# Content-dependent 3x3 filter: one spreading product a group, no join of the stores, and the store of a strip in two parts

**Profile.** One profiled execution on the slowest core, in us unless ns is written; L12 is line 12 of the kernel. 1 busy time (PEld: TensorE's weight loads), 2 busy tenths in 40 slices (PEclk: granted clock), 3 DMA queues, 4 the chain that ended last, 5 costly groups with the idle time before them and its releaser, 6 DMA issues. The chain is left out here.

```text
span 2423.1 us, 50555 instructions
## 1 busy us (share of the span) xinstructions
PE 2232.9 (92%) x16832; PEld 1804.3 (74%) x16832; DVE 1493.4 (62%) x2651; ACT 1002.2 (41%) x2145; POOL 1253.5 (52%) x1133
## 2 busy tenths in 40 slices
PE   8999999999898889899989888879988897998997
PEld 4555555555798889745579888879988887998987
DVE  1334355343887677525388667767876775876876
ACT  1222222222354455422245444545544553554554
POOL 1000699969398622279029849425987721322322
PEclk9999999999899999999999999999999998999999
DMA  9999999999999999999989999998999998999996
GB/s 388 356 344 343 364 365 375 359 375 346 246 392 374 333 385 360 394 382 357 341 260 391 371 323 369 388 371 296 363 397 337 355 361 287 383 371 372 365 367 277
DMA packets 235541, 859.39 MB, mean 355 GB/s; under 512 B 20416, under 2 KB 29632, under 8 KB 170816
## 3 DMA queue, kind: packets, MB, share of 16 engines
q1 hardware_dynamic: 114112, 420.88, 48.6%
q0 software_dynamic: 40832, 292.04, 30.8%
q10 hardware_dynamic: 80384, 143.68, 18.5%
HBM read 564.49 MB, written 292.03 MB: 353 GB/s over the span
## 5 line engine op out<-in xcount | busy, mean ns | idle before, releaser
L511 PE MATMUL bank<-band,shared 128*128 128x140 f32 x9728 | 1375.9, 293 | 52.2 <-ACT out_rows L613 46.5
L511 PEld LDWEIGHTS bank<-band,shared 128*128 128x128 f32 x9728 | 1252.4, 195 | 58.8 <-ACT out_rows L613 26.5
L613 ACT COPY out_rows<-bank 128x420 f32<-128x420 f32 (+1 forms) x1792 | 806.9, 466 | 771.3 <-PE bank L511 584.8
L762 DVE STREAM_TRANSPOSE shared<-x_rows 128x768 f32<-128x768 f32 (+1 forms) x896 | 795.5, 888 | 0.2 <-issue 0.2
L749 DVE TENSOR_TENSOR band<-bank,const_sb 128x420 f32<-128x420 f32 x768 | 443.0, 577 | 380.8 <-PE bank L496 367.2
L931 POOL TENSOR_TENSOR out_rows<-out_rows 128x504 f32<-128x504 f32 x248 | 316.5, 1277 | 582.2 <-ACT out_rows L613 574.6
L404 PE MATMUL bank<-x_rows,comp_sb 128*64 128x512 f32 x2048 | 499.7, 609 | 13.2 <-DMA x_rows<-x 12.7
L496 PE MATMUL bank<-kw_strip,spread_sb 128*128 128x126 bf16 (+3 forms) x2688 | 310.0, 223 | 101.6 <-DMA kw_strip<-coefs 84.5
L569 ACT COPY shared<-bank 128x512 f32<-128x512 f32 x256 | 149.5, 585 | 598.5 <-PE bank L404 580.7
L870 POOL TENSOR_TENSOR norm<-norm,const_sb 128x16 f32<-128x16 f32 (+3 forms) x128 | 373.1, 2915 | 7.4
L418 PEld LDWEIGHTS bank<-gen_sb,shared 128*128 128x128 f32 x2048 | 250.2, 191 | 165.1 <-issue 145.4
(11 more groups left out here) (49 smaller groups left out, 795.1 us busy)
## 6 DMA issues: line engine op xcount, KB each, us to landing
x_rows<-x SPq DMA_DIRECT2D x256, 1024.0 KB, 8.0
out<-out_rows POOLq DMA_DIRECT2D x120, 2048.0 KB, 14.3
x_rows<-x SPq DMA_DIRECT2D x256, 512.0 KB, 16.8
x_rows<-x ACTq DMA_DIRECT2D x256, 512.0 KB, 14.1
kw_strip<-coefs SPq DMA_DIRECT2D x120, 80.0 KB
planes<-map_rows ACTq DMA_DIRECT2D x96, 96.0 KB, 6.6
out<-out_rows POOLq DMA_DIRECT2D x4, 2304.0 KB, 13.4
out<-out_rows POOLq DMA_DIRECT2D x4, 1792.0 KB, 14.2
```

What stands on the lines that cost most here:

```text
L511: last = nc.tensor.matmul(o[:, :, b * ZC:b * ZC + cols], turned[r][:, b, c * P:(c + 1) * P], band[r][:, b, :, 0:cols], start=True, stop=Tr ...
L613: nc.scalar.copy(out_rows[buf][:, c, :, t * GROUP_COLS:t * GROUP_COLS + cols], blend_ps[(2 * (j * GROUPS + t) + c) % OUT_BANKS][:, 0:OR * ...
L762: nc.vector.transpose(turned[(j * GROUPS + t) % RING][:, 0:n].rearrange("p b c -> p (b c)"), bass.AP(x_rows[j % SLOTS], PAD + t * GROUP_CO ...
```

**Timings so far.**

- time, median of 3: 2421.74 us (2418.47 to 2422.53)
- profiled execution: 2424.92 us, span 2423.1 us
- TensorE busy: 2232.9 us (92%)
- VectorE busy: 1493.4 us (62%)
- ScalarE busy: 1002.2 us (41%)
- GpSimd busy: 1253.5 us (52%)
- DMA: 859.39 MB in 235541 packets, 355 GB/s

**Reference program.**

```python
B, C, H, W = (4, 256, 256, 256)            # fp32
compressed = einsum('bchw,oc->bohw', x, w_comp)                 # 256 -> 64 channels
logits = conv3x3(compressed, w_gen, 'SAME') + b_gen             # 9 maps
kw = softmax(logits, axis=1).reshape(B, H, W, 3, 3) * hamming2d
kw = kw / (kw.sum(axis=(-1, -2), keepdims=True) + 1e-08)        # 9 coefficients a pixel
xp = pad(x, 1, mode='reflect')
agg = sum(xp[:, :, i:i+H, j:j+W] * kw[i*3+j][:, None] for i in range(3) for j in range(3))
return x + (x - agg)
```

**Modification.** The planes of coefficients are stored in an order that turns with the image row's number mod 3, so that one matrix serves all ten rows of a strip, and a group takes one spreading product instead of three. For this the store of a chunk of coefficients is cut by row number mod 3, and each part in up to two transfers. The join at the end of an image goes; ScalarE waits for the stores and additions of the image before by their counts. A strip's store becomes two transfers: rows 4 and up are issued before the addition of the right-hand columns, rows up to 4 after it.

```diff
@@ constants
-            for phase in range(K):
+            for turn in range(K):
                 for part in range(PARTS):
-                    spread[part * KK + (r - phase + 2) % K * K + s % K, phase, r * IC + s] = 1
+                    spread[(r + turn + 1) % K * KK + part * K + s % K, turn, r * IC + s] = 1
@@ store_rows
-        lo = 1 if is_first(m, j) else 0
-        hi = SR + 1 if is_last(m, j) else SR
+        lo = SR // 2 if part else 1 if is_first(m, j) else 0
+        hi = SR // 2 if not part else SR + 1 if is_last(m, j) else SR
@@ spread (TensorE)
-            for phase in range(K):
-
-                rows = len(range(phase, OR, K))
-                src = bass.AP(kw[j % KW_BUFS], phase * KW_PITCH + t * GROUP_COLS,
-                              [[OR * KW_PITCH, P], [ZC, len(blocks)], [K * KW_PITCH, rows], [1, cols]])
-                dst = bass.AP(o, phase * ZC, [[512, P], [OR * ZC, len(blocks)], [K * ZC, rows], [1, cols]])
-                last = nc.tensor.matmul(dst, spread_sb[:, phase, :], src,
-                                        start=True, stop=True, skip_group_check=True)
+            src = bass.AP(kw[j % KW_BUFS], t * GROUP_COLS,
+                          [[OR * KW_PITCH, P], [ZC, len(blocks)], [KW_PITCH, OR], [1, cols]])
+            dst = bass.AP(o, 0, [[512, P], [OR * ZC, len(blocks)], [ZC, OR], [1, cols]])
+            last = nc.tensor.matmul(dst, spread_sb[:, j * SR % K, :], src,
+                                    start=True, stop=True, skip_group_check=True)
@@ collect (ScalarE)
-            if t == 0 and not (in_first(m) and j < OUT_BUFS):
-                act.wait_ge(stored[buf], 16 * (img * STORES_OF[buf] + m * (LOOP_STRIPS // OUT_BUFS) + j // OUT_BUFS))
-            if is_first(m, j):
-                if t == 0:
-                    act.wait_ge(carried, CARRIES_BEFORE + img * CARRIES)
-            elif not (in_first(m) and j < OUT_BUFS) and t in (0, HALF_GROUPS):
+            reused = img > 0 or not in_first(m) or j >= OUT_BUFS
+            if t == 0 and reused:
+                act.wait_ge(stored[buf], STORE_PARTS * 16 * (img * STORES_OF[buf] + m * (LOOP_STRIPS // OUT_BUFS) + j // OUT_BUFS))
+            if reused and t in (0, HALF_GROUPS):
                 part = int(t > 0)
-                act.wait_ge(carried, CARRIES_BEFORE + img * CARRIES + m * (2 * LOOP_STRIPS) + (2 * (j - OUT_BUFS) + part + 1))
+                if not in_first(m) or j >= OUT_BUFS:
+                    act.wait_ge(carried, CARRIES_BEFORE + img * CARRIES + m * (2 * LOOP_STRIPS) + (2 * (j - OUT_BUFS) + part + 1))
+                elif j == (STRIPS - 2) % OUT_BUFS:
+                    act.wait_ge(carried, CARRIES_BEFORE + (img - 1) * CARRIES + (2 * (STRIPS - 2) + part + 1))
@@ chunk (GpSimd): store of the coefficients
-            nc.gpsimd.dma_start(
-                coefs[bass.ds(img, 1)].rearrange("n q h w -> h (n q) w")[ht * P:(ht + 1) * P, :, w0:w0 + cols],
-                pieces[:, :, 0:cols]).then_inc(coefs_stored, 16)
-            yield
+            for rows in COEF_ROWS:
+                turn = (ht * P + rows.start) % K
+                mine = pieces[rows, :, 0:cols]
+                dst = coefs[bass.ds(img, 1)].rearrange("n q h w -> (n h) q w")[
+                    ht * P + rows.start:ht * P + rows.stop:rows.step, :, w0:w0 + cols]
+                for i, end, to in ((0, K - turn, turn), (K - turn, K, 0)):
+                    if i < end:
+                        nc.gpsimd.dma_start(dst[:, to * KK:(to + end - i) * KK], mine[:, i * KK:end * KK])\
+                            .then_inc(coefs_stored, 16)
+                yield
@@ blend (GpSimd)
-            store_rows(nc.gpsimd, img, 0, 0)
+            for part in range(STORE_PARTS):
+                store_rows(nc.gpsimd, img, 0, 0, part)
             for s in range(1, STRIPS):
                 carry_rows(img, s, 0)
                 next(steps, None)
                 next(steps, None)
+                pool.wait_ge(collected, COLLECTS_BEFORE + 2 * group(img, s + 1))
+                store_rows(nc.gpsimd, img, *divmod(s, LOOP_STRIPS), 1)
                 carry_rows(img, s, 1)
                 pool.wait_ge(carried, CARRIES_BEFORE + img * CARRIES + 2 * s)
-                store_rows(nc.gpsimd, img, *divmod(s, LOOP_STRIPS))
+                store_rows(nc.gpsimd, img, *divmod(s, LOOP_STRIPS), 0)
                 next(steps, None)
             for _ in steps:
                 pass
-
-            for b in range(OUT_BUFS):
-                pool.wait_ge(stored[b], 16 * STORES_OF[b] * (img + 1))
-            nc.gpsimd.tensor_tensor(spare[:], spare[:], numbers[:, 0:1], ALU.mult).then_inc(carried, 1)
```

More of the change, by code:

```diff
@@ L82 @@
 HALF_GROUPS = 3
-CARRIES = 2 * (STRIPS - 1) + 1
+CARRIES = 2 * (STRIPS - 1)
+STORE_PARTS = 2
 CHUNK_COLS = [9 * ZC, W - 9 * ZC]
@@ L88 @@
 CHUNKS = (H // P) * len(CHUNK_COLS)
+WHOLE_ROWS = P // K * K
+COEF_ROWS = [slice(a, WHOLE_ROWS, K) for a in range(K)] + [slice(a, a + 1, 1) for a in range(WHOLE_ROWS, P)]
+COEF_STORES = [sum(1 + (0 < (ht * P + rows.start) % K) for rows in COEF_ROWS) for ht in range(H // P)]
 assert STRIPS == TILES and STRIPS % SLOTS == 0 and QROWS * IC == Q and 0 < LAST_COLS <= ZC
@@ L166, in build @@
     primer = sb("primer", [P, 32])
-    spare = sb("spare", [P, 1])
     at = 0
@@ L232, in group, with coef_stores @@
         return img * IMAGE_GROUPS + s * GROUPS + t
+    def coef_stores(chunks):
+        return sum(COEF_STORES[n % CHUNKS // len(CHUNK_COLS)] for n in range(chunks))
     def cols_of(t):
@@ L293, in in_first, with store_rows @@
         return isinstance(m, int) and m == 0
-    def store_rows(queue, img, m, j):
-        lo = 1 if is_first(m, j) else 0
-        hi = SR + 1 if is_last(m, j) else SR
+    def store_rows(queue, img, m, j, part):
+        lo = SR // 2 if part else 1 if is_first(m, j) else 0
+        hi = SR // 2 if not part else SR + 1 if is_last(m, j) else SR
         at = img * (C * H * W) + m * (LOOP_STRIPS * SR * W) + (j * SR - 1 + lo) * W
@@ L337, in first_kw @@
             if j == 0:
-                sp.wait_ge(coefs_stored, 16 * CHUNKS * (img + 1))
+                sp.wait_ge(coefs_stored, 16 * coef_stores(CHUNKS * (img + 1)))
                 sp.wait_ge(cleared, 1)
@@ L905, in chunk @@
             if n:
[L906 to L909, removed]
+                pool.wait_ge(coefs_stored, 16 * coef_stores(n))
+            high, mid, low = (pieces.rearrange("p (i part j) w -> p part i j w", i=K, part=PARTS)[:, part, :, :, 0:cols]
+                              for part in range(PARTS))
+            nothing = number("0", cols).unsqueeze(1).unsqueeze(2).to_broadcast((P, K, K, cols))
+            whole_coef = coef[:, :, 0:cols].rearrange("p (i j) w -> p i j w", i=K)
+            rest = weighed[:, :, 0:cols].rearrange("p (i j) w -> p i j w", i=K)
             step(nc.gpsimd.tensor_tensor(high, whole_coef, nothing, ALU.add))
@@ L958, in _ @@
         pool.wait_ge(const_in, 32)
-        nc.gpsimd.memset(spare[:], 0.0)
         def at_once(steps):
@@ L971, in _ @@
         blend(3, iter(()))
+        for b in range(OUT_BUFS):
+            pool.wait_ge(stored[b], STORE_PARTS * 16 * STORES_OF[b] * images)
 _INS = ["x", "w_comp", "w_gen", "b_gen", "const"]
```

**Estimate beforehand.** The prediction saw TensorE and the DMAs as close limits in the blend stages, with TensorE waiting for data when the DMAs were full. It summed 2421.7 - 35 - 15 + 25 = 2397 us, between 2345 and 2440 us.

**Effect.** The edit saved 3.6% of the run time.

| | before | after |
|---|---|---|
| time, median | 2422.14 us (4 runs, 2418.47 to 2426.10) | 2332.8 us (4 runs, 2330.57 to 2339.57) |
| ratio, 95% interval | | 0.9636 [0.9615, 0.9657] |
| profiled span | 2423.1 us | 2337.8 us |

The kernel became faster by 3.6%, 89 us between the medians.

The account below looks back on a forecast made before the run.

Parts of the forecast that it names:

- the price of the smaller packets: Strip stores: 4 KB rows instead of 8 KB add 24 ns a pair, 50 us at worst, half counted: +25 us.
- The other two terms: Spreading products in the blends, -35 us; removed join of the stores at the starts of blends 2 and 3, -15 us.
- Reading the DMA share as a full load: Blend stages: a DMA share near 1.03 was taken to mean the DMAs are full, close beside TensorE's limit.
- One spreading product: Blend stages: one bf16 product per group takes 120 to 150 us off TensorE; a quarter counted, -35 us.
- The join: -15 us: Starts of blends 2 and 3: removing ScalarE's 30.9 us wait recovers 16 us of lost DMA share, taken as -15 us.
- The issues on GpSimd: More issues at 742 ns each, 128 for stores and about 100 for coefficients, mostly fall in GpSimd's idle time.

**Why the prediction was wrong.**

**The main cause.** The change took 3.6%, 89 us, and some two thirds of it come from cutting each strip's store by rows, which halves its packets from 8 KB to 4 KB. That edit alone, on the kernel before, took the time to 2353.4 us against 2413.9 (ratio 0.976). Taken out of the new kernel it cost 65 us (2397.3 us against 2332.8). Cut between channels instead, with two transfers but packets of 8 KB, the store gave nothing (2397.4 us); with both row halves issued after the last addition, so without the early start that the new kernel gives the lower half, it kept nearly all of the gain (2337.2 us). It is the packet size. Most of the rest came from dropping the join, the wait for all stores at an image's end.

**How it works here.** While stores and loads ran together, the DMA engines took one packet in turn from each queue: in 6 us of the kernel before 207 of the store, 207 and 205 of the two load queues, in 12 us of the kernel after 632, 634 and 629. At 8 KB against twice 2 KB the store got two thirds of the bytes. It was done in some 7.4 us (1.70 MB moved in 6 us, 2.10 MB to move), with 1.0 MB of the strip's 2.24 MB of loads. The other 1.24 MB went alone. A stretch of loads alone moved 347 GB/s (3.6 us for them), one of the new kernel with its store made whole again 241 GB/s (5.1 us). By this estimate a strip takes 11.0 us or more, and TensorE waited for late coefficients for 84.5 us over the run; the last blend took 356.7 us for 31 strips, 11.5 each. At 4 KB the store and the loads get equal bytes, which is what a strip needs, and both run side by side at 412 GB/s: 4.33 MB a strip in 10.5 us by the same estimate; measured were 331.5 us for 31 strips, 10.7 each. That packets of 8 KB were not slow in themselves is seen from the 419 GB/s that the engines moved during such a store. Changing the turns the other way, all pixel loads on one queue with the store's packets still 4 KB, brought back the store's two thirds (286 packets of it against 285 of loads) and stretches of loads alone, and took 2565 us; how much of that is due to its slightly later issue of half the loads, or to the slower single queue (208 GB/s for loads alone), was not separated. The Trainium skill says in "DMA: Bandwidth & Descriptors", section "Queues, rings and completion order", that each engine goes round the queues and changes only at the boundary of a packet; the counts agree. Its section "SWDGE vs HWDGE vs iDMA" gives 4096 B as the preferred largest packet of a transfer issued by GpSimd. The measurements agree in part: pieces of 2 KB went at 3.6 KB a packet, but pieces of 8 KB went as packets of 8 KB.

**The step that failed: the price of the smaller packets.** The forecast counted that cutting a packet of 8 KB into two of 4 KB costs the DMA engines 24 ns a pair, and put this at +25 us of time, +50 us at worst. The time of one packet was estimated well: 160 ns, and 0.478 x 250 x 16 / 12626 = 151 ns was measured in the last blend, so two take 303 ns where one of 8 KB took 296. What failed was to treat the DMA engines' work as fixed, with each packet adding to it. What the size set was how the engines divided themselves between stores and loads. The load packets became cheaper: 95 ns in the kernel before, 0.259 x 250 x 16 / 12640 = 82 ns after. The measured value of the term is -60 us: it was wrong by its sign, 85 us apart, more than the 64 us between the forecast and the measured time. The other two terms erred against each other, as the next paragraphs show.

**Reading the DMA share as a full load stands behind it.** The forecast took a share of 1.03 as the sign that the DMAs bind. The share stood at 1.03 in stretches of 369 and of 394 GB/s before, and stands at 1.04 at 412 GB/s now. With loads alone on one queue it reached 1.08 at 208 GB/s. The profile before had it: with the engines busy for nine tenths or more, slices of 6 us in its last blend ran from 244 to 422 GB/s.

**One spreading product: 120 to 150 us off TensorE and a gain of 35 us.** Both were too much. The forecast scaled a fp32 product of 140 columns (141 ns busy) to 180 to 210 ns for a bf16 product of 420 columns; three times 141 ns would be 423 ns, and no row gave the step between. Measured over all groups, the one product was busy for 334 ns where the three took 346 ns together, so 299.4 us instead of 310.0; in a full group it was 0.35 us against 0.36. A little more came off behind it: where TensorE was never idle a full group took 1.62 us instead of 1.67, and a strip 10.1 us instead of 10.5 (410 of 83 matmuls a strip in 50 us against 461 of 97). In the new kernel TensorE's busy time is 2172.8 us with one product and 2206.1 us with three put back, 33 us apart. With the DMA engines at 10.5 us a strip at best, that has little room to show: with three products put back the time was 2333.9 us against 2332.8, by the ratios at most 10 us.

**The join: -15 us.** Right in place and sign; in size right or too small, by which numbers one takes. From the last store of one image to the first of the next the kernel took 24.4 and 24.2 us and now 17.9 and 14.6 us, 16 us in sum. Put back into the new kernel the join made these two gaps 25.2 and 24.9 us, 18 us more, and the profiled execution 14 us longer. By the medians it cost 24 us and by the ratios 34 us, and what these have beyond the gaps is not accounted for. ScalarE waited 35.7 us for it in two places.

**The issues on GpSimd: mostly in its idle time.** The record does not bear this out everywhere. The second of the four blends, one of those beside a refinement, gained nothing in the profiled execution (385.0 us from its first store to its last, 378.9 before), though the split of the store alone, without the new coefficient stores, brought it to 373.4 us. Whether the added issues did this was not tested. With four transfers a strip the kernel took 2403 us, with GpSimd busy for 188.95 of 200 us beside a refinement.

**The sum.** From the medians: split 60 us, join 24, single product 1, early start 4, in all 89 us against the 89 between the two medians. That it comes out so exactly is partly luck. The new kernel was timed on another occasion than the rest; by the ratios the join, the product and the early start come out 9 to 10 us larger each, and the sum too large. The parts also depend on each other. Without the split, dropping the join and two of three products brought only 15 us (2397.3 us against 2412.7); and while the join is there, the single product and the early start bring nothing beside the split (ratio 0.9779 with them, 0.9761 without). The order of the causes is the same by either reckoning: the split first, then the join.

**What to carry to other kernels.**

When stores and loads share the DMA engines, try packets in the proportion of the bytes that each queue must move in the same time; here halving the store's contiguous pieces, from 8 to 4 KB, was worth 2.4% at no change in bytes or order. Read the GB/s beside the DMA share, in slices finer than one strip's period of 10 to 11 us: here a full share with a swinging rate meant that stores and loads took turns in the wrong proportion. Moving the loads from two queues to one was not neutral here: 2565 us against 2333, with a slightly later issue.

**What the hardware showed that I had not expected.**

- Loads in packets of 2 KB by themselves moved 347 GB/s in one stretch, 241 in another from two queues, and 208 GB/s from one queue, with the engines counted as full; beside stores the engines moved 412 to 419 GB/s in all. The stretches from two queues differ in how even the queues were: 180 and 177 packets at 347 GB/s, 288 and 201 at 241 GB/s, and with the store cut by channel 170 and 42 in 2 us at 211 GB/s. Why loads alone are slower no run here shows. The Trainium skill, "DMA: Bandwidth & Descriptors", section "Issuing engines are not separate DMA queues", holds that spreading transfers over issuing engines only saves issue time. The run with all pixel loads on one queue took 2565 us against 2333; part of that may be its later issue. But with loads alone on one queue the engines were counted as full (1.08) and moved 208 GB/s; that does not fit that section, and the measurement decides.
- One bf16 product of 420 columns took 0.35 us in a full group and three of 168, 126 and 126 columns 0.36 us together. With weights of 128x128 loaded three times instead of once, a whole full group took 1.67 us instead of 1.62 where TensorE was never idle: 50 ns for two products and two weight loads fewer.
